# Constant products on TensorE in the waits of a one-core vision tower

## What was changed

A helper multiplies a 128x128 identity by a constant 128x256 tile into a given PSUM bank, n times; nothing reads the result. TensorE calls it before the first half of each norm turn (its number depends on the norm and on the pair), before the waits of the count and of the place in a route, at the end of the routes, before the first turn of the switch route, and before the first small turn of the softmax attention, where a wait for a free bank also moves ahead of it.

```diff
+def idle_products(c, pe, bank, n):
+    for _ in range(n):
+        pe.matmul(bank[:, 0:256], c.ident[:, :], c.before.rearrange("p a b -> p (a b)"), start=True, stop=True)

 class Norm:
-    def __init__(..., gain=None, shift=None):
+    def __init__(..., gain=None, shift=None, idle=(0, 0, 0, 0)):
+        self.idle = idle
     def turn(self, pe, jobs, key):
         _, q, p = key
         lo, n = self.parts[p]
+        if p == 0:
+            idle_products(self.c, pe, jobs.bank(key), self.idle[q])
         pe.wait_ge(self.s["norm_rows"], 2 * q + 2)

 # norm_and_turn: the tokenizer's first norm, and behind expert layers 1 and 2
+            norm = Norm(..., idle=(22, 3, 3, 0))
 # tokenizer_attention and tokenizer_ffn, two layers each
+            norm = Norm(..., idle=(4, 1, 1, 0))
 # nystrom_apply
+            norm = Norm(..., idle=(2, 2, 2, 0))
 # attention_out
+            norm = Norm(..., idle=(10, 2, 2, 0))

 # Places.count
+        idle_products(self.c, pe, bank, 5 if self.K == 2 else 3)
         pe.wait_ge(s["chosen"], 1)
 # Places.place
+        idle_products(self.c, pe, bank, 8 if self.K == 2 else 5)
         pe.wait_ge(s["blocks_ready"], 1)
 # route_top2 and switch_route, after the last product
+                idle_products(c, pe, c.bank[7], 9)
 # switch_route
                     if kind == "turn":
                         _, g, k = key
+                        if (g, k) == (0, 0):
+                            idle_products(c, pe, bank, 9)
                         pe.wait_ge(s["normed"], 4 * (g + 1))
 # softmax attention
                         b, hg = group(p)
+                        small.bank_free(pe, ("turn", p))
+                        if p == 0:
+                            idle_products(c, pe, small.bank(("turn", p)), 6)
                         pe.wait_ge(*big.taken(("s", 2 * p + 1)))
-                        small.bank_free(pe, ("turn", p))
```

More of the change, by code:

```diff
@@ L204, with __init__ @@
 class Norm:
-    def __init__(self, c, mem, s, X, XN, XT, width, eps, gain=None, shift=None):
+    def __init__(self, c, mem, s, X, XN, XT, width, eps, gain=None, shift=None, idle=(0, 0, 0, 0)):
+        self.idle = idle
         self.c, self.s, self.X, self.XN, self.XT, self.width, self.eps = c, s, X, XN, XT, width, eps
@@ L302, in norm_and_turn @@
             jobs = Jobs(c, s, Norm.turns(width))
-            norm = Norm(c, mem, s, X, XN, XT, width, eps, gain, shift)
+            norm = Norm(c, mem, s, X, XN, XT, width, eps, gain, shift, idle=(22, 3, 3, 0))
             @block.vector
@@ L417, in tokenizer_attention @@
             jobs = Jobs(c, s, order)
-            norm = Norm(c, mem, s, c.X, c.XN, c.YT, DT, c.eps5, c.col(f"tok_ln2_g{layer}"), c.col(f"tok_ln2_b{layer}"))
+            norm = Norm(c, mem, s, c.X, c.XN, c.YT, DT, c.eps5, c.col(f"tok_ln2_g{layer}"), c.col(f"tok_ln2_b{layer}"), idle=(4, 1, 1, 0))
             @block.gpsimd
@@ L593, in tokenizer_ffn @@
             names = (("tok_ln1_g1", "tok_ln1_b1"), ("lnf_g", "lnf_b"))[layer]
-            norm = Norm(c, mem, s, c.X, c.XN, c.YT, DT, c.eps5, c.col(names[0]), c.col(names[1]))
+            norm = Norm(c, mem, s, c.X, c.XN, c.YT, DT, c.eps5, c.col(names[0]), c.col(names[1]), idle=(4, 1, 1, 0))
             @block.gpsimd
@@ L1666, in nystrom_apply @@
             jobs = Jobs(c, s, order)
-            norm = Norm(c, mem, s, c.H, c.XN, c.XT, D, c.eps5)
+            norm = Norm(c, mem, s, c.H, c.XN, c.XT, D, c.eps5, idle=(2, 2, 2, 0))
             @block.gpsimd
@@ L2822, in attention_out @@
             scaled = mem.enter_context(nc.sbuf_tensor("first_scaled_mean", [P, NT], F32))
-            norm = Norm(c, mem, s, c.XN, c.XN, c.XT, D, c.eps5, c.col("moe3_gamma"), c.col("moe3_beta"))
+            norm = Norm(c, mem, s, c.XN, c.XN, c.XT, D, c.eps5, c.col("moe3_gamma"), c.col("moe3_beta"), idle=(10, 2, 2, 0))
             @block.gpsimd
```

## The program it belongs to

```python
h = _L0_tok_ref(x, ...)                         # patches, 2 x (attention, feed-forward), norm, head
h = h + _L0_attn_ref(_layernorm(h), ...)        # gated convolutions, memory heads
h = h + _L0_ffn_ref(_layernorm(h), ...)
h = h + _L1_attn_ref(_layernorm(h), ...)        # Nystrom attention
h = h + _L1_ffn_ref(_layernorm(h), ...)         # 8 experts, top 2
h = h + _L2_attn_ref(_layernorm(h), ...)        # one step of test-time training
h = h + _L2_ffn_ref(_layernorm(h), ...)         # 16 experts, top 1, capacity 64
h = h + _L3_attn_ref(_layernorm(h), ...)        # softmax attention
h = h + _L3_ffn_ref(_layernorm(h), ...)         # 8 experts, top 2
return h

# an expert layer, in short
logits = tokens @ router_w                      # choose the experts
h = act(tokens_of_expert @ w1[e]); y = h @ w2[e]
out = sum over chosen experts of gate * y
```

## The kernel as it stood

| | |
|---|---|
| median of 3 runs | 1245.43 us (1240.25 to 1248.59) |
| profiled execution, own time | 1248.43 us |
| its span in the profile | 1246.7 us |
| TensorE busy | 1046.0 us (84%) |
| TensorE weight loads | 823.1 us (66%) |
| VectorE, ScalarE, GpSimd busy | 519.8, 379.6, 286.6 us |
| mean granted TensorE clock | 0.87 of full |

### Profiler output for the unedited kernel

One profiled execution on the slowest core, in us unless ns is written; L12 is line 12 of the kernel. 1 busy time (PEld: TensorE's weight loads), 2 busy tenths in 40 slices (PEclk: granted clock), 3 DMA queues, 4 the chain that ended last, 5 costly groups with the idle time before them and its releaser, 6 DMA issues. The chain is left out here.

```text
span 1246.7 us, 21999 instructions
## 1 busy us (share of the span) xinstructions
PE 1046.0 (84%) x8683; PEld 823.1 (66%) x8683; DVE 519.8 (42%) x1264; ACT 379.6 (30%) x881; POOL 286.6 (23%) x324
## 2 busy tenths in 40 slices
PE   7788888698998979975999489659995989659995
PEld 7566576455556869954999355459994555449994
DVE  0483673455045345654222463442225155551222
ACT  0444534323323322311344230302222234422222
POOL 1100596311112000023543000023431100124431
PEclk9888988889898698965999689859997879759998
DMA  9500000000000051023754294016651700026553
GB/s 367 168 1 1 1 1 1 3 1 1 1 1 2 2 125 33 4 76 102 229 180 144 74 207 83 26 56 176 175 164 41 152 1 2 1 62 194 176 167 112
DMA packets 42214, 103.18 MB, mean 83 GB/s; under 512 B 6528, under 2 KB 22976, under 8 KB 41984
## 3 DMA queue, kind: packets, MB, share of 16 engines
q1 hardware_dynamic: 31632, 79.97, 23.1%
q0 software_dynamic: 7248, 16.03, 4.7%
q10 hardware_dynamic: 3232, 5.77, 1.3%
HBM read 90.25 MB, written 11.50 MB: 82 GB/s over the span
## 5 line engine op out<-in xcount | busy, mean ns | idle before, releaser
L2151 PE MATMUL psum<-moe_w,moe_hidden 128*128 128x192 f32 x552 | 99.4, 331 | 0.0
L248 PE MATMUL psum<-ident,normed 128*96 128x128 f32 (+1 forms) x168 | 35.7, 345 | 71.7 <-DVE normed L239 58.2
L2151 PEld LDWEIGHTS psum<-moe_w,moe_hidden 128*128 128x128 f32 x552 | 88.6, 190 | 2.9
L248 PEld LDWEIGHTS psum<-ident,normed 128*96 128x96 f32 (+1 forms) x168 | 21.4, 157 | 84.1 <-DVE normed L239 43.2
L2095 POOL DMA_INDIRECT returned_rows<-moe_rows,moe_goes_to x46 | 47.1, 1024 | 123.2 <-DVE moe_rows L2226 62.1
L2136 PE MATMUL psum<-moe_rowsT,moe_w 128*128 128x128 f32 x552 | 73.2, 285 | 1.9 <-ACT moe_rowsT L2176 1.2
L2136 PEld LDWEIGHTS psum<-moe_rowsT,moe_w 128*128 128x128 f32 x552 | 71.1, 201 | 2.8 <-ACT moe_rowsT L2176 1.6
L2195 ACT ACTIVATE moe_hidden<-psum,moe_w 128x128 f32<-128x128 f32 x138 | 38.1, 375 | 66.2 <-PE psum L2141 66.2
L1752 POOL DMA_INDIRECT moe_rows<-token_rows,moe_source x46 | 45.7, 993 | 27.9 <-issue 20.4
L2151 PE MATMUL psum<-switch_w,switch_hidden 128*128 128x192 f32 x276 | 49.7, 331 | 0.0
L2141 PE MATMUL psum<-moe_rowsT,moe_w 64*128 64x128 f32 x552 | 45.3, 299 | 0.0
(11 more groups left out here) (488 smaller groups left out, 2341.6 us busy)
## 6 DMA issues: line engine op xcount, KB each, us to landing
moe_w<-moe_w_dram SPq DMA_DIRECT2D x46, 576.0 KB, 3.9
switch_w<-switch_w_dram SPq DMA_DIRECT2D x23, 576.0 KB, 3.9
experts_w<-moe_w_dram SPq DMA_DIRECT2D x2, 2304.0 KB, 13.9
experts_w<-moe_w_dram SPq DMA_DIRECT2D x6, 768.0 KB, 20.4
experts_w<-switch_w_dram SPq DMA_DIRECT2D x1, 4608.0 KB, 24.9
experts_w<-switch_w_dram SPq DMA_DIRECT2D x3, 1536.0 KB, 37.8
patches<-patches_dram ACTq DMA_DIRECT2D x8, 512.0 KB, 12.0
patches<-patches_dram SPq DMA_DIRECT2D x8, 512.0 KB, 18.0
```

Source lines behind the costliest of these rows:

```text
L248: last = pe.transpose(jobs.bank(key)[0:n, i * P:(i + 1) * P], self.XN[:, 2 * q + i, lo:lo + n], self.c.ident[:, :])
L2151: last = pe.matmul(c.bank[2 * u][:, 0:D], hid[b % 2][:, m, :], r2[b % RING2][:, m, :], start=(m == 0), stop=(m == FT - 1))
```

## Timing with the edit

The edit hardly moved the run time (-0.4%).

The changed kernel takes 1238.94 us (median of 16 runs, 1228.05 to 1248.47) against 1241.82 us for the kernel before, run beside it (median of 16, 1239.19 to 1248.74). The ratio is 0.996 with a 95% interval of 0.9941 to 0.9978: about 5 us faster (0.004 x 1241.8), not the 15 that were forecast. One run of the changed kernel, 1248.47 us, is classed as slow and left out of the ratio. Gains of whole kernels in us are taken from ratios throughout; they can differ from the difference of two medians, which here is 2.9 us.

What follows compares the result with a forecast made beforehand. TensorE was taken as busiest overall, but waiting for DMA and VectorE where the change acts, then running at half clock. Terms 8 + 14 - 4 - 1 = 17, taken as 15, gave 1230 us, 8 times in 10 between 1216 and 1244.

Steps and rivals of the forecast that it cites:

- a batch which fits its wait holds the clock up: In norms and routes: added products during TensorE's waits keep the clock high, so following products take 0.43 us rather than 0.86.
- The tokenizer's four short norms: Four tokenizer norms leave the clock low for about 5 us each; closing these was worth about 2 each, 8 us together.
- the row that it names: The profile row for the tokenizer stretch from 220 to 240 us, with a mean clock of 0.74.
- the term of 4 us for the long batches: Tokenizer's first norm loses about 4 us because the clock is still high there; about zero behind the two expert layers.
- 14 us for three routes: Three routes save 12 to 15 us, entered as 14, from faster logits (about 3 us) and first expert blocks.
- The first expert blocks were to bring up to 3 us each: Behind each route: first blocks save up to 3 us if the clock holds, less where rows still come by DMA.
- 21 us forecast ahead of the long batches: Whole kernel without the long-batch loss: 8 from tokenizer norms plus 14 from routes, less 1 for products overrunning waits.

## Review

### Why the prediction was wrong in size and only in part right in mechanism

Three groups of products make up the change. The long batches are the 22, 3 and 3 products in the tokenizer's first norm and in the norms behind expert layers 1 and 2. The short batches are the 1 to 10 products in front of the other norms' turns and the 6 in the softmax attention. The routes' products are the 3 to 9 before the waits, and the 9 at the end, of the three routes.

Main cause: the long batches cost about 10 us, where 4 were forecast, and take back two thirds of what the rest brings. Without them the change takes 1230.72 us against 1244.23 before (ratio 0.9881, 0.986 to 0.9903: 14.8 us faster); with them its ratio is 0.996 (0.9941 to 0.9978: 5 us). The difference is 0.0079 x 1242, about 10 us. Alone, the long batches make the kernel slower by 9 us (ratio 1.0073).

Stage by stage, in us between starts of the same VectorE instructions in the traces (before; the long batches alone; the whole change; the whole change without the long batches; the short batches alone):

```
                                       before  long   whole  no long  short
up to the first attention products      55.6   59.8   60.0   55.4    55.0
rest of the tokenizer                   170.5  169.6  164.5  166.1   163.8
norm and logits of the first route       10.7   10.2    7.3   10.2    10.1
first expert blocks, layer 1             24.4   24.6   24.0   22.9    23.5
training step                            81.6   84.5   84.5   81.4    80.9
turns and logits of the switch route     12.4   10.2    9.7    9.8    12.4
first expert blocks, layer 2             14.3   14.6   15.5   15.3    13.3
softmax attention, its first part        27.9   28.0   23.7   23.7    23.7
its end, output and logits of layer 3    38.3   38.3   34.0   35.4    35.4
first expert blocks, layer 3             13.0   12.6   12.4   15.6    12.7
whole span of the traced execution     1246.7 1249.0 1232.1 1232.8  1229.7
```

The last line warns of what one trace per kernel can tell: the whole change and the one without long batches differ by 0.7 us in these executions and by about 10 in the runs. Single stages are read from the table, the 10 us are not.

- That a batch which fits its wait holds the clock up, and that the products behind then take less, was right. The short batches alone brought 12 us (1233.87 us against 1245.88, ratio 0.9903); the sixteen passes of the tokenizer's feed-forward behind one of them went from 9.83 to 7.10 us. The tokenizer's four short norms, forecast at 8 us, brought 4 to 7. (The 5 us of low clock per norm in that forecast do not follow from the row that it names: 0.74 over 20 us is 10 us at the low level, 0.26 x 2 x 20.)
- The first step that failed is the term of 4 us for the long batches: even behind each of the two expert layers, 4 lost in the tokenizer's first norm. In the first norm the loss was 4.2 and 4.4 us in two traces, as forecast: 9.73 us of products in a wait of 3.56. Behind the first expert layer the forecast was right as far as it looked, to the products next in line (2.1 us late and 3.3 saved, where 2.7 and 3 were forecast). What it left out is that the clock's next fall moves: before, it lay under VectorE's work in the training step and cost 0.8 us; with the 22 products it lies on products that TensorE bounds, which take 10.29 us against 7.11. That is 3.0 to 3.2 us in every one of the four traces that have these products, and in none of the four that lack them. Behind the second expert layer the norm is even (32.0 against 32.1 us).
- How the 10 us divide is settled only in part. The traces show about 4.3 in the first norm and 3.2 in the training step, less about 1 that the norm ahead of it wins. The runs divide them otherwise. The whole change without the first norm's products has the ratio 0.9943 (0.9924 to 0.9962), only 2 us below the whole change's and within its interval, and 7.7 us above the one without any long batch. The two batches behind expert layers alone cost nothing (0.9998, 0.9978 to 1.0017); in that trace they also win 2.2 us in the switch route's turns and logits, which the routes' own products win in the whole change. That the long batches together cost about 10 is shown by intervals that do not meet; the rest of the split stays open.
- The second step that failed is a size: 14 us for three routes. The routes' products alone brought 2.6 (ratio 0.9979). The first expert blocks were to bring up to 3 us each. In layer 1 of the whole change the first block's products did fall from 2.93 to 1.60 us, but TensorE then waited 3.81 us for rows by DMA, and the second block took 2.77 as before. In layer 3 of the kernel without long batches the second block even went from 1.50 to 2.77. Over the three layers the first expert blocks took 0.2 us longer than before in the whole change and 2.1 us longer without long batches, but 2.2 us less with the short batches alone, which leave the routes as they were. The logits of the first route fell from 6.97 to 4.04 us in the trace of the whole change, but took 6.81 to 6.89 in the three other traces with the same products in front of their norm.
- One gain was missing from the sum: the six products in front of the softmax attention's first small turn, with 4.2 us in three of the four traces that have them (27.9 to 23.7), and none in the fourth.
- In numbers of the sum: 21 us forecast ahead of the long batches, 14.8 measured; 4 forecast as their cost, about 10 measured; 17, taken as 15, against 5. So both steps missed by about 6 us. The routes alone missed by more, 14 against 2.6; that the 21 was not missed by as much is luck, since gains that the sum did not hold, as in the softmax attention, made up for part of it.

The batches did lift the clock, from 0.87 to 0.935 in the mean of the two profiles; but 107.8 us of the span is now the added products themselves.

The Trainium skill, page "TensorE: Matmul & The Clock Gate", section "What's actually happening", says that how many products run at the low clock changes from run to run of one kernel. The runs agree in kind: the mean granted clock of the changed kernel lay between 0.921 and 0.936 over 15 runs. Which products differ can be seen between kernels alone, with one trace of each: the same logits behind the same two products took 4.04 us in one and 6.89 in another. The section "HAM oscillation — how this bites in real kernels" of the same page counts half of the throttled time as time lost. By that the whole change would have brought some 80 us, an estimate: the low-clock time fell from 324 us (0.13 x 2 x 1246.7) to 160 us (0.065 x 2 x 1232.1). It brought 5, so here the measurement differs. The likely reason, argued and not measured, is that much of that time held waits, or work off the chain that ends last.

### What to carry to other kernels

Put filler products only where they end before the data that TensorE waits for arrives, even at half clock, and where dense work that TensorE bounds follows, and not another wait. A batch that is longer than its wait delays the very chain that it was to speed up: 22 products in a wait of 3.56 us put the work behind them back by 4.4 us. Judge such a change by runs of its parts and by the stages behind them, not by the mean clock: the whole change, with the highest mean clock (0.935 in its profile), was slower than the short batches alone at 0.893 (ratios 0.996 and 0.9903). A moved dip of the clock can cost as much as a closed one saves (3.2 us lost in the training step against 2.7 won in the tokenizer's feed-forward), so look a few stages on for where it has gone.

### What the runs showed of the hardware that was not expected

A dip of the clock cost little where VectorE set the pace: thirty-two passes took 7.21 us in a dip and 5.44 without it, and VectorE came out of that stretch of the training step 0.8 us later (22.2 against 21.5 us). A dip on products that TensorE bounds cost 3.2 us. Runs of the changed kernel spread wider than those of before, 1228 to 1246 us (15 runs) against 1239 to 1249 (16 runs), and the faster ones had the higher mean clock (0.933 to 0.936 in the three fastest, 0.921 to 0.926 in the three slowest). The traces of the related kernels show dips at different places for the same products, in the logits and in the softmax attention, each worth 3 to 4 us; that this makes the spread is likely but not shown.
